# A four-layer graph network: edges sorted by destination read as runs from their arrays, in place of a pass that scatters one record for each edge

**Profiler page.** How to read it: one execution, slowest core, us unless ns; L and a number is a source line. 1 busy time by engine, 2 the same in 40 slices (tenths; PEclk the granted TensorE clock), 3 DMA queues, 4 the chain that set the end, 5 groups by cost and what they waited for, 6 DMA issues and landing times. The chain is left out here.

```text
span 4295.8 us, 31255 instructions
## 1 busy us (share of the span) xinstructions
PE 1964.4 (46%) x8447; PEld 1157.2 (27%) x8448; DVE 2453.7 (57%) x6188; ACT 652.5 (15%) x1861; POOL 2876.7 (67%) x3004
## 2 busy tenths in 40 slices
PE   0135555342343110116766767757634345454553
PEld 0123343221122000003434535435422223221221
DVE  1868888554355232336868968779856467511111
ACT  0024443110001000002222222223200000000000
POOL 0067777676773777776777747777477767477776
PEclk9999999866666555557877878878856566677776
DMA  9034444444531223221232212232133533222321
GB/s 350 26 110 123 123 124 124 136 131 123 98 101 35 55 56 54 56 57 48 56 51 55 57 33 60 58 53 61 41 99 104 107 89 108 49 53 52 53 53 45
DMA packets 244829, 350.86 MB, mean 82 GB/s; under 512 B 85224, under 2 KB 171443, under 8 KB 244650
## 3 DMA queue, kind: packets, MB, share of 16 engines
q0 software_dynamic: 108848, 231.30, 22.8%
q1 hardware_dynamic: 123562, 82.71, 6.6%
q10 hardware_dynamic: 12240, 34.82, 2.0%
HBM read 266.99 MB, written 81.60 MB: 81 GB/s over the span
## 5 line engine op out<-in xcount | busy, mean ns | idle before, releaser
L1305 POOL DMA_INDIRECT rows<-convolution_rows,sources x850 | 816.5, 961 | 324.0 <-issue 255.7
L150 POOL DMA_INDIRECT rows<-attention_rows,sources x425 | 403.1, 949 | 198.5 <-issue 128.6
L150 POOL DMA_INDIRECT rows<-second_rows,sources x425 | 401.9, 946 | 197.9 <-issue 129.2
L150 POOL DMA_INDIRECT rows<-last_rows,sources x425 | 401.9, 946 | 170.6 <-issue 129.2
L150 POOL DMA_INDIRECT rows<-first_rows,sources x425 | 402.4, 947 | 158.8 <-issue 126.2
L649 POOL DMA_INDIRECT records<-stage,rows x391 | 399.0, 1021 | 134.7 <-issue 110.0
L1778 DVE TENSOR_TENSOR rows<-rows,edge_weights 128x1024 f32<-128x1024 f32 (+6 forms) x65 | 66.7, 1026 | 445.0 <-DMA rows<-last_rows,sources 443.0
L999 PE MATMUL weighted<-rows,ident 128*128 128x512 f32 (+3 forms) x244 | 158.3, 816 | 317.3 <-DVE rows L898 317.3
L1331 PE MATMUL node<-one_over_count,messages 128*128 128x128 f32 x1700 | 278.3, 341 | 51.1 <-ACT messages L1388 51.1
L1165 DVE TENSOR_REDUCE acc<-rows 128x128 f32<-128x1792 f32 (+15 forms) x25 | 94.8, 3792 | 359.8 <-DMA rows<-second_rows,sources 359.8
L1331 PEld LDWEIGHTS node<-one_over_count,messages 128*128 128x128 f32 x1700 | 274.8, 256 | 75.4 <-ACT messages L1388 69.6
(11 more groups left out here) (385 smaller groups left out, 4643.1 us busy)
## 6 DMA issues: line engine op xcount, KB each, us to landing
records<-fill_image ACTq DMA_DIRECT2D x85, 400.0 KB, 11.4
records<-records SPq DMA_DIRECT2D x43, 640.0 KB, 4.2
stage<-in_edge_attr SPq DMA_DIRECT2D x97, 256.0 KB
rows<-convolution_rows,sources POOLq DMA_INDIRECT x850, 2.5
rows<-first_rows,sources POOLq DMA_INDIRECT x425, 2.6
rows<-second_rows,sources POOLq DMA_INDIRECT x425, 2.5
rows<-attention_rows,sources POOLq DMA_INDIRECT x425, 2.8
rows<-last_rows,sources POOLq DMA_INDIRECT x425, 2.5
```

What stands on the lines that cost most here:

```text
L150: nc.gpsimd.indirect_dma_start(out=G[:, at[t] + f - OFF[t], 0:width], out_offset=None, in_=table, in_offset=bass.IndirectOffsetOnAxis(ap=K ...
L1305: nc.gpsimd.indirect_dma_start(out=G[:, uat[u] + k, :], out_offset=None, in_=K.tb[i], in_offset=bass.IndirectOffsetOnAxis(ap=K.idx[:, f0 + ...
```

**Starting point.**

| | before |
|---|---|
| time, median of 3 runs | 4294.2 us (4291.47 to 4294.24) |
| profiled execution: its time, its span | 4297.83 us, 4295.8 us |
| busy PE, PEld | 1964.4 us (46%), 1157.2 us (27%) |
| busy DVE, ACT, POOL | 2453.7 us (57%), 652.5 us (15%), 2876.7 us (67%) |
| granted TensorE clock, mean | 0.744 |
| moved by DMA | 350.86 MB, mean 82 GB/s |

**Reference program.**

```python
o = argsort(dst, stable=True); src = src[o]; dst = dst[o]        # in setup_inputs

def L0(x, ...):                      # x: [3125, 128]; own loop edges are added to src, dst
    h = einsum('nd,hdf->nhf', x, W)
    alpha = leaky_relu((h * att_src).sum(-1)[src] + (h * att_dst).sum(-1)[dst], 0.2)
    alpha = softmax of alpha over the edges of each dst
    out = segment_sum(h[src] * alpha[:, :, None], dst) + bias
    return (out - out.mean(0)) / sqrt(out.var(0) + 1e-5) * gamma + beta

def L1(x, edge_attr, ...):
    edge_agg = segment_sum(edge_attr @ We + be, dst)     # edge_attr_128
    x_comb = concatenate([x, edge_agg], -1)
    h = x_comb + segment_sum(x_comb[src], dst)
    return relu(h @ W1 + b1) @ W2 + b2

x = x + L0(relu(layernorm(x)))
x = x + L1(relu(layernorm(x)), edge_attr_128)
x = x + L2(relu(layernorm(x)), edge_attr_4)      # two convolutions over edges, then attention
x = x + L3(relu(layernorm(x)), edge_attr_16)
```

**Patch.**

`place_edges`, the records and their fill are gone. Since the edges are sorted, those of one node are a run that begins at the sum of the degrees ahead of it; `count_and_sort` now also makes that sum, compares each destination with the next one (a graph that is not sorted goes to the general path), and makes the layer norm and first projection of all 25 tiles, which are scattered beside x. `attention_layer` reads the runs of each tile with indirect DMAs whose offset is the first edge of a node: one each for sources, 4 and 16 attributes, and one for each 12 slots of the 128 attributes (48 in all). Slots behind the end of a run are masked (ScalarE multiplies the attributes by the mask), and the places of the sources are looked up by one-hots there. K.X is used as the attributes' ring and loaded in the phase behind.

```diff
+XW = D + 4
+OW = D + 8
+PW = 12
 GU = 2
...
         @block.scalar
         def _(ac):
-            ac.wait_ge(s_p, 4)
-            fill = K.rec[0:P * S, :].rearrange("(p c k) w -> c p (k w)", p=P, k=5)
-            for c in range(S // 5):
-                ac.dma_start(fill[c], K.image[:, :, :].rearrange("p k w -> p (k w)")).then_inc(K.s_fill, 16)
             ac.wait_ge(s_w, loads[0])
...
+        @block.scalar
+        def _(ac):
+            def act(t):
+                if t >= 2:
+                    ac.wait_ge(s_t, t - 1)
+                nc.scalar.activation(h[:, t % 2, :], xs[:, t, 0:D], ACT.Relu, bias=nb[:, t:t + 1],
+                                     scale=rs[:, 0, t:t + 1]).then_inc(s_h, 1)
+
+            def turn(t):
+                if t >= 2:
+                    ac.wait_ge(s_mm, t - 1)
+                ac.wait_ge(s_t, t + 1)
+                nc.scalar.copy(hT[:, t % 2, :], pt[t % 2][:, 0:P]).then_inc(s_hc, 1)
+
+            def keep(t):
+                ac.wait_ge(s_mm, t + 1)
+                nc.scalar.copy(xs[:, t, XW:XW + OW], pm[t % 2][:, 0:OW]).then_inc(s_ev, 1)
+
+            ac.wait_ge(s_ln, 1)
+            steps(act, turn, keep)
 
...
+            ve.wait_ge(s_x, 32)
+            for t in range(TILES):
+                m = nc.vector.bn_stats(st6[:, t, :], xs[:, t, 0:D])
+            link(m)
+            for t in range(TILES):
+                m = nc.vector.bn_aggr(mv[:, t, :], st6[:, t, :])
+            link(m)
+            inverse_root(nc, link, mv[:, :, 1], rs[:, 0, :], rs[:, 1, :], 1.0)
+            nc.vector.scalar_tensor_tensor(out=nb[:, :], in0=mv[:, :, 0], scalar=-1.0, in1=rs[:, 0, :],
+                                           op0=ALU.mult, op1=ALU.mult).then_inc(s_ln, 1)
...
+            def turn(t):
+                pe.wait_ge(s_h, t + 1)
+                if t >= 2:
+                    pe.wait_ge(s_hc, t - 1)
+                nc.tensor.transpose(pt[t % 2][:, 0:P], h[:, t % 2, :], K.ident[:, :]).then_inc(s_t, 1)
+
+            def project(t):
+                pe.wait_ge(s_hc, t + 1)
+                if t >= 2:
+                    pe.wait_ge(s_ev, t - 1)
+                nc.tensor.matmul(pm[t % 2][:, 0:OW], hT[:, t % 2, :], K.w0[:, :], start=True, stop=True).then_inc(s_mm, 1)
+
+            steps(turn, project)
+            pe.wait_ge(s_r1, 3)
...
             po.wait_ge(s_q, 2)
             for t in range(TILES):
+                po.wait_ge(s_ev, t + 1)
                 nc.gpsimd.indirect_dma_start(
                     out=K.xj, out_offset=bass.IndirectOffsetOnAxis(ap=qi[:, 0, t:t + 1], axis=0),
                     in_=xs[:, t, :], in_offset=None).then_inc(s_sc, 16)
...
-def place_edges(nc, B, A, K):
...
+            xj = K.xj.rearrange("(t p) w -> p t w", p=P)
+            with nc.allow_non_contiguous_dma(reason="columns of the nodes"):
+                sp.dma_start(node[:, :, :], xj[:, :, D:XW]).then_inc(s_node, 16)
+            sp.dma_start(K.own0[:, :, :], xj[:, :, XW:XW + OW]).then_inc(s_own, 16)
...
-            gather(nc, po, K, G, 132, K.t0, at, need, s_acc, s_rows, s_idx)
+            def runs(t):
+
+                n = SLOTS[t]
+                if t >= RT:
+                    po.wait_ge(s_lo, t - RT + 1)
+                    po.wait_ge(s_meta, TILE_UNITS[t - RT][-1] + 1)
+                for k, (to, of, w) in enumerate(((src, A["src"].rearrange("(x a) -> x a", a=1), 1),
+                                                 (a4, flat["edge_attr_4"], 4), (a16, flat["edge_attr_16"], 16))):
+                    nc.gpsimd.indirect_dma_start(
+                        out=to[:, t % RT, 0:n * w], out_offset=None, in_=of,
+                        in_offset=bass.IndirectOffsetOnAxis(ap=fi[:, k, t:t + 1], axis=0)).then_inc(s_run[t % RT], 16)
+
+            def attributes(i):
+                t, k, n = PARTS[i]
+                before = max(pneed[i], i - 4)
+                if before >= 0:
+                    po.wait_ge(s_agg, before + 1)
+                nc.gpsimd.indirect_dma_start(
+                    out=attr[:, pat[i] * D:(pat[i] + n) * D], out_offset=None, in_=flat["edge_attr_128"],
+                    in_offset=bass.IndirectOffsetOnAxis(ap=fi[:, 3 + k // PW, t:t + 1], axis=0)).then_inc(s_at4[i % 4], 16)
+
+            po.wait_ge(s_first, 1)
+            waited = 0
+            runs(0)
+            runs(1)
+            for t in range(TILES):
+                if t + 2 < TILES:
+                    runs(t + 2)
+                parts = list(TILE_PARTS[t])
+                po.wait_ge(s_idx, t + 1)
+                for u in TILE_UNITS[t]:
+                    before = max(need[t], UNITS[u - NSEM][0] if u >= NSEM else -1) + 1
+                    if before > waited:
+                        po.wait_ge(s_acc, before)
+                        waited = before
+                    _, f0, n, _ = UNITS[u]
+                    for f in range(f0, f0 + n):
+                        nc.gpsimd.indirect_dma_start(
+                            out=G[:, at[t] + f - OFF[t], :], out_offset=None, in_=K.t0,
+                            in_offset=bass.IndirectOffsetOnAxis(ap=raw[:, f:f + 1], axis=0)).then_inc(s_rows[u % NSEM], 16)
+                    if parts:
+                        attributes(parts.pop(0))
 
...
+            def sources(t):
+
+                n, o = SLOTS[t], OFF[t]
+                ve.wait_ge(s_run[t % RT], RUNS[t])
+                link(nc.vector.tensor_scalar(mask[:, o:o + n], K.iota[:, 0:n], first[:, 2, t:t + 1], None, ALU.is_ge))
+                link(nc.vector.scalar_tensor_tensor(out=mask[:, o:o + n], in0=K.iota[:, 0:n], scalar=end[:, t:t + 1],
+                                                    in1=mask[:, o:o + n], op0=ALU.is_lt, op1=ALU.mult))
+                nc.vector.scalar_tensor_tensor(out=raw[:, o:o + n], in0=src[:, t % RT, 0:n], scalar=1.0,
+                                               in1=mask[:, o:o + n], op0=ALU.add, op1=ALU.mult).then_inc(s_idx, 1)
+                if t >= 2:
...
+                link(nc.vector.tensor_scalar(half[:, 0, 0:n], src[:, t % RT, 0:n], P - 1, None, ALU.bitwise_and))
+                link(nc.vector.tensor_scalar(half[:, 1, 0:n], src[:, t % RT, 0:n], 7, None, ALU.arith_shift_right))
+                link(nc.vector.tensor_copy(slo[:, t % 2, 0:n], half[:, 0, 0:n]))
+                nc.vector.tensor_copy(shi[:, t % 2, 0:n], half[:, 1, 0:n]).then_inc(s_lo, 1)
...
+            def places(t):
+
+                def onehots(u):
+                    _, f0, n, groups = UNITS[u]
+                    k = f0 - OFF[t]
+                    if u >= 2:
+                        ve.wait_ge(s_pt, u - 1)
+                    nc.vector.tensor_scalar(meta[:, u % 2, 0:n, 5], mask[:, f0:f0 + n], 0.0, None,
+                                            ALU.is_equal).then_inc(s_pad, 1)
+                    if u >= 2:
+                        ve.wait_ge(s_lk, u - 1)
+                    for g0, gn, gi in groups:
+                        ve.wait_ge(s_sp, gi + 1)
+                        nc.vector.tensor_scalar(OT[:, u % 2, g0 - f0:g0 - f0 + gn, :], spread[:, 0:gn, :], K.part[:, 0:1],
+                                                None, ALU.is_equal).then_inc(s_oh, 1)
+
+                def select(u):
                     _, f0, n, _ = UNITS[u]
-                    b = u % RB
-                    ve.wait_ge(s_rec[b], 16 * (u // RB + 1))
-                    nc.vector.tensor_copy(K.idx[:, f0:f0 + n], R[:, b, 0:n, W_SRC]).then_inc(s_idx, 1)
-                    if i == 0 and t >= 2:
+                    k = f0 - OFF[t]
+                    link(nc.vector.tensor_tensor(sh[:, 0:n, :], bc(shi[:, t % 2, k:k + n].unsqueeze(2), [P, n, TILES]),
+                                                 bc(K.iotab[:, 0:TILES].unsqueeze(1), [P, n, TILES]), ALU.is_equal))
+                    ve.wait_ge(s_lk, u + 1)
+                    link(nc.vector.tensor_tensor(ss[:, 0:n, :, :], look[:, 0:n, :, :],
+                                                 bc(sh[:, 0:n, :].unsqueeze(2), [P, n, 2, TILES]), ALU.mult))
+                    ve.sem_inc(s_sel, 1)
+                    link(nc.vector.tensor_reduce(pos[:, 0:n], ss[:, 0:n, :, :].rearrange("p k a h -> p k (a h)"), AX.X, ALU.add))
+                    link(nc.vector.scalar_tensor_tensor(out=K.idx[:, f0:f0 + n], in0=pos[:, 0:n], scalar=1.0,
+                                                        in1=mask[:, f0:f0 + n], op0=ALU.add, op1=ALU.mult))
+
+                units = TILE_UNITS[t]
+                for k, u in enumerate(units):
+                    onehots(u)
+                    if k:
+                        select(units[k - 1])
+                select(units[-1])
+
+            def gather_sum(t):
+
+                for j, i in enumerate(TILE_PARTS[t]):
+                    n = PARTS[i][2]
+                    ve.wait_ge(s_msk, i + 1)
+                    if j == 0 and t >= 2:
                         ve.wait_ge(s_at, t - 1)
-                    to = part[:, :] if i else agg[:, t % 2, :]
...
+            for k in range(4):
```

(150 more changed lines are left out.)

433 lines of the change are left out of this document (91 added, 342 removed).

**Outcome.** Run time went down by 8.9%.

| | before | after |
|---|---|---|
| time, median of 4 runs each | 4294.09 us | 3914.55 us (3910.03 to 3916.92) |
| ratio | | 0.9115, 95% interval 0.9104 to 0.9127 |
| span of the profiled execution | 4295.8 us | 3912.7 us |
| indirect DMAs issued by GpSimd | 391 + 425 in the removed pass and the first layer | 548 in the first layer |

The kernel is 380 us faster. These are the stretches of the trace after that answer to the earlier trace rows: constants, count_and_sort, attention_layer, and the start of the phase behind. Each stretch ends where VectorE's first instruction of the next phase starts; the end of the layer is that start less VectorE's wait before it (4.5 us after, 1.2 us before).

What follows compares the result with a forecast made beforehand. Barrier-closed phases show their gains in full; GpSimd's indirect DMA issue paces the first layer, with VectorE close. Sum: 4294 - 540 (pass) - 60 (first phase) + 28 (count) + 199 (layer) + 5 (x) = 3926 us, range 3840 to 4040.

Steps and rivals of the forecast that it cites:

- 540 - 199 = 341: Removed pass and first layer: 540 us of ranking and scattering go, the layer grows by 199 us.
- The layer's length: First layer: predicted to go from 571 to about 770 us.
- 548 calls at 1.24 us: First layer: GpSimd's issuing of indirect DMAs sets the pace, 682 us of issue.
- 275 + 225 = 500 us: First layer: VectorE's 275 us plus about 225 us for added one-hots, selection and sum, hand-overs not included.
- VectorE's some 750 us: First layer: VectorE, with hand-overs to TensorE and ScalarE, may take the pace over at this length.
- 45 us of waits: First layer: GpSimd waits about 45 us because reuse of the 25-slot attribute ring waits for VectorE's sums.
- The other 45 us: First layer: about 45 us for the first runs, the node columns and the last tile.
- The first phase: Constants: without the 85 fills weights land earlier, about 21 us of VectorE work remains; about 52 us, gain 60.
- The count: count_and_sort: a layer norm and 25 projections with their scatters add an estimated 28 us.
- Loading x again: Behind the first layer: loading x again costs about 5 us.
- What would have made it slower: First layer: 48 attribute gathers split per 512 bytes, about 650 us more, some 4580 us; chance of slower 0.04.

**Why the prediction was right, and where a step missed.**

The prediction was 3926 us and the measured time 3914.55 us. Its sum was a gain of 368 us; the two traces differ by 383.1 us.

**The main cause.** The pass that ranked edges and scattered records is gone, and the first layer grew by less than the pass had taken: the two together took 1108.6 us and the first layer now takes 767.5, 341.1 less, where 540 - 199 = 341 was predicted. In calls: GpSimd issued 391 scatters and 425 gathers, which took 1037.6 us with their gaps, and issues 548 indirect DMAs now, which take 683.8, 353.8 us less; its waits and the ends of the two phases are 12.7 us more. The pass was held by its calls: without ranks and look-ups, but with all scatters, it still took 513 of its 537 us, while with plain stores in place of the scatters it took 497. So VectorE's ranks and look-ups alone would have held it only 40 us lower. Both engines' work had to go for the gain, and the change takes away both.

**The layer's length was right, its reason only in part.** The prediction said that GpSimd's issuing paces the layer, 548 calls at 1.24 us, 682 us (measured 683.8), that VectorE comes close, and that it may take over at about 750 us. VectorE's work was forecast as 275 + 225 = 500 us and is 482. But GpSimd does not pace the layer alone. With 98 calls moved to SyncE, and VectorE's work kept, the layer fell from 767.5 to 747.5 us and not by the 122 us that the calls had cost; with the look-up left out and all calls kept, it fell to 752.8; with both, to 653.3. The layer stands on two limits within 6 us of each other, and the prediction, which named VectorE's some 750 us, gave no sum for its hand-overs. What made the forecast hit is that the calls, the waits and the ends do add up to the layer as it is, not that calls can be taken from it for 1.24 us each. VectorE's longest waits in it are for TensorE (131.3 us), whose granted clock was 0.62 in the layer, a mean between its two levels, and 1.00 in the removed pass; no run changes the clock, so its share stays open.

**The waits were of the right size and for another reason.** The prediction put 45 us of waits down to the ring of 25 attribute slots. GpSimd's 48 attribute fetches waited for nothing but issue. It waited 54.2 us for the ring of gathered rows (60 places, freed when TensorE has summed what VectorE weighted), 53.3 of it in two waits next to the tile of 41 slots. The other 45 us, for the first runs and the last tile, were 6.0 + 23.4 us. That the two errors nearly cancel is luck: 90 predicted, 83.6 measured.

**The first phase** was predicted to fall from 112 to 52 us, with 21 us of VectorE's work behind the weights, and fell from 109.3 to 56.2: VectorE had them at 38.8 us, and 17.4 us followed. With the fill put back it took 105.5 us again, so the fill is the cause of 49.3 of the 53.1 us. Only part of that is the traffic that held the weights back (37.6 us of VectorE's wait); the rest is ScalarE, which was still issuing fills when TensorE needed its result (11.6 us). Before the change, the first 109.3 us moved 347 GB/s with the DMA engines 93% busy. The Trainium skill gives about 358 GB/s as what each core gets when both cores of an HBM domain stream (DMA: Bandwidth & Descriptors, Bandwidth). The 347 GB/s lie just below that, but this kernel ran on one core, and no run here shows which limit it met.

**The count was the term that was mis-sized.** The phase `count_and_sort` was to grow by 28 us for a layer norm and 25 projections and grew by 6.1 (134.0 to 140.1). The projections run on TensorE and ScalarE while VectorE sorts, and the 25 scatters that carry them waited for VectorE's last column (once) and never for a projection. Only VectorE's norm, some 9 us ahead of the sort, is on the path, and src's preparation, which went, gives part of it back. Adding the new work's own length was wrong here, since most of it ran on engines that were waiting; this step missed by 22 us, the first phase by 7 the other way, and together they are the 15 us by which the sum was short.

**Loading x again** was put at 5 us: VectorE waits 4.5 us for it, and all behind the layer takes 5.0 us more.

**What would have made it slower** was an attribute fetch of 6 KB a partition that costs GpSimd a piece for every 512 bytes. It costs 944 ns, as the others do. The Trainium skill says that for a DMA of this kind the profiler's window ends with the last descriptor, not with the data (Perfetto Trace Analysis, DMA Instruction — SWDGE (GPSIMD)); the trace agrees: the same 944 to 950 ns on GpSimd stand beside 2.4 us to landing for the sources and 4.7 us for the attributes.

**What to carry to other kernels.**

Where GpSimd issues gathers and scatters one after the other, count the calls first: here 1.25 us each, with 164 bytes at most or with 6 KB for each partition, so one call that fetches a whole run of sorted neighbours replaces many that move single records. Before taking more calls away, look at what the other in-order engine needs for the same stretch: where two chains are of one length, relieving either gives little (20 and 15 us here) and only both together give much (114 us). New work on engines that wait anyway is priced by what it delays, not by its length.

**What the runs showed of the hardware that was not expected.**

- A scatter of 128 records took GpSimd 1021 ns in the mean while VectorE was busy for 446 of 537 us, and 959 ns with VectorE's work mostly left out: 24 us over 391 calls. 23 us of it lie in 60 calls of 1.01 to 1.47 us, and each of these lay across three or four in a row of VectorE's rank comparisons, a SCALAR_TENSOR_TENSOR of 343 ns that reads PSUM and SBUF. Of the 294 calls that met at most one comparison none took over 1 us, but 37 that met three or four, mostly earlier in the call, took no longer either. The Trainium skill describes that some VectorE instructions lock GpSimd out of a shared SBUF port, so that it cannot write descriptors (SBUF — State Buffer, SBUF: two separate sides). The direction agrees, but no run here shows the port.
- An engine that issues many large DMAs is held by them: ScalarE's 85 fills of 400 KB were issued between 2.4 and 101.0 us, a median of 1028 ns and up to 4610 ns each, and its first activation came at 103.6 us. Without them, the same activation waited only for its weights, 36.6 us.
